# Expert weights issued by ScalarE in four pieces of 512 KB instead of by the sync engine in eight of 256 KB

## The edit

The eight issues in the sync engine's loop are dropped. ScalarE issues two halves of w1 and two of w2, three between the last copy of the own units' outputs and `copy_ctx(1)`, one behind `copy_ctx(1)`. TensorE's waits count two pieces each.

```diff
-W1_AFTER, W2_AFTER = UNITS[6:10], UNITS[10:14]
-W1_PIECE, W2_PIECE = E * HID // len(W1_AFTER), E // len(W2_AFTER)
+HALF_W1, HALF_W2 = E * HID // 2, E // 2
 # sync engine, in the loop over units:
-                if u in W1_AFTER:
-                    piece = W1_AFTER.index(u)
-                    cols = slice(piece * W1_PIECE, (piece + 1) * W1_PIECE)
-                    sp.dma_start(w1[:, cols], w1_d[:, cols]).then_inc(w1_in, 16)
-                if u in W2_AFTER:
-                    piece = W2_AFTER.index(u)
-                    experts = slice(piece * W2_PIECE, (piece + 1) * W2_PIECE)
-                    sp.dma_start(w2[:, experts, :, :], w2_d[:, experts, :, :]).then_inc(w2_in, 16)
 # TensorE:
-                    pe.wait_ge(w1_in, 16 * len(W1_AFTER))
+                    pe.wait_ge(w1_in, 16 * 2)
-                    pe.wait_ge(w2_in, 16 * len(W2_AFTER))
+                    pe.wait_ge(w2_in, 16 * 2)
 # ScalarE:
+            def load_w1(half):
+                cols = slice(half * HALF_W1, (half + 1) * HALF_W1)
+                act.dma_start(w1[:, cols], w1_d[:, cols]).then_inc(w1_in, 16)
+
+            def load_w2(half):
+                experts = slice(half * HALF_W2, (half + 1) * HALF_W2)
+                act.dma_start(w2[:, experts, :, :], w2_d[:, experts, :, :]).then_inc(w2_in, 16)
...
             copy_outputs(own[6])
             copy_outputs(own[7])
+            load_w1(0)
+            load_w1(1)
+            load_w2(0)
             copy_ctx(1)
+            load_w2(1)
             copy_out(1)
             exps(cross[0], 0)
```

## The program it belongs to

```python
x = layernorm(x + L0_attn(x, ...))             # x: 8 x 256 x 128, 16 heads of 8
x = layernorm(x + L0_xattn(x, ctx_1024, ...))  # ctx_1024: 8 x 512 x 128
x = layernorm(x + L0_ffn(x, Wg, W1, W2))       # W1: 8 x 128 x 256, W2: 8 x 256 x 128
# L0_ffn:
probs = softmax(x @ Wg); top_w, top_i = top_k(probs, 2)     # top_w divided by its sum
h = square(relu(einsum('td,edh->teh', xt, W1)))
out = einsum('te,ted->td', combine, einsum('teh,ehd->ted', h, W2))
```

## Where the time went without the edit

| | |
|---|---|
| time, median of 3 | 82.72 us (82.32 to 83.37) |
| profiled execution | 83.06 us, span of its slowest core 81.4 us |
| spans of the 8 cores | 79.4 to 81.4 us |
| TensorE busy | 71.3 us (88%) |
| VectorE busy | 57.8 us (71%) |
| ScalarE busy | 48.0 us (59%) |
| DMA | 5.05 MB, mean 62 GB/s |

### Its profile

How to read it: one execution, slowest core, us unless ns; L and a number is a source line. 1 busy time by engine, 2 the same in 40 slices (tenths; PEclk the granted TensorE clock), 3 DMA queues, 4 the chain that set the end, 5 groups by cost and what they waited for, 6 DMA issues and landing times.

```text
span 81.4 us, 2088 instructions; the slowest of 8 cores (79.4 to 81.4 us)
## 1 busy us (share of the span) xinstructions
PE 71.3 (88%) x721; PEld 48.4 (59%) x721; DVE 57.8 (71%) x134; ACT 48.0 (59%) x115; POOL 32.3 (40%) x80
## 2 busy tenths in 40 slices
PE   3999997988889797889989699999999999999900
PEld 1325755744556554644646355567589999999800
DVE  5972987876677169999586777997117894978870
ACT  1415373357277682175967496888895524779910
POOL 7895778867635427778006572001000020002000
PEclk9999999999999999999999999999999999999999
DMA  1889500064004400044150241300000000000011
GB/s 13 253 132 328 196 1 1 0 252 146 1 3 128 105 28 8 12 103 119 40 128 5 78 142 39 110 29 0 1 0 8 0 0 0 0 0 8 0 32 32
DMA packets 3593, 5.05 MB, mean 62 GB/s; under 512 B 992, under 2 KB 1504, under 8 KB 3584
## 3 DMA queue, kind: packets, MB, share of 16 engines
q1 hardware_dynamic: 3392, 4.84, 20.7%
q10 hardware_dynamic: 192, 0.08, 0.4%
HBM read 3.71 MB, written 0.13 MB: 47 GB/s over the span
## 4 chain that ended last, share of the span: by engine, by line
PE 55%; DVE 24%; issue 5%; DMA 5%; ACT 4%; POOL 3%; DVEq 0%; POOLq 0%; SPq 0%; ACTq 0%
PE ps_key L474 11%; DVE neg_max L1093 11%; PE ps_u L496 8%; PE ps_score L606 8%; PE ps_score L459 5%; DMA q_spread<-max_rows 5%; PE ps_score L429 4%; DVE acc L1158 4%; PE ps_key L620 3%; PE ps_key L576 3%; PE ps_score L620 2%; POOL probs L361 2%; PE ps_x L504 2%; ACT probs L835 2%; PE ps_x L525 1%
## 5 line engine op out<-in xcount | busy, mean ns | idle before, releaser
L1093 DVE TENSOR_REDUCE neg_max<-ps_score 128x4 fp32r<-128x2048 f32 (+2 forms) x16 | 26.0, 1626 | 6.0 <-PE ps_score L459 5.7
L835 ACT ACTIVATE probs<-ps_key 128x512 f32<-128x512 f32 x44 | 24.6, 596 | 7.6 <-PE ps_key L474 6.9
L474 PE MATMUL ps_key<-q_spread,k_cross 128*128 128x512 f32 x32 | 12.7, 460 | 0.8 <-DMA q_spread<-max_rows 0.8
L312 POOL TENSOR_TENSOR rstd<-var_eps,minus_half 128x1 f32<-128x1 f32 x5 | 2.8, 553 | 24.3 <-DVE var_eps L1115 24.1
L341 POOL TENSOR_SCALAR q_spread<-q_cross 32x128 fp32r<-32x128 f32 x32 | 9.3, 291 | 7.8 <-issue 4.3
L496 PE MATMUL ps_u<-probs,v_cross 128*32 128x128 f32 x256 | 9.9, 278 | 0.1
L606 PE MATMUL ps_score<-x2T,w 128*128 128x128 f32 x64 | 8.6, 276 | 0.0
L361 POOL TENSOR_SCALAR_AFFINE_SELECT probs<-probs 128x512 f32<-128x512 f32 x8 | 5.8, 728 | 6.6 <-ACT probs L835 6.5
L496 PEld LDWEIGHTS ps_u<-probs,v_cross 128*32 128x32 f32 x256 | 6.1, 109 | 3.6 <-issue 1.6
L474 PEld LDWEIGHTS ps_key<-q_spread,k_cross 128*128 128x128 f32 x32 | 5.5, 187 | 4.3 <-issue 1.5
L606 PEld LDWEIGHTS ps_score<-x2T,w 128*128 128x128 f32 x64 | 7.9, 192 | 0.0
(11 more groups left out here) (131 smaller groups left out, 113.1 us busy)
## 6 DMA issues: line engine op xcount, KB each, us to landing
w<-w_dram SPq DMA_DIRECT2D x8, 256.0 KB, 3.5
k_cross<-kc_hi SPq DMA_DIRECT2D x2, 256.0 KB, 2.5
cross_pack<-cross_pack_dram SPq DMA_DIRECT2D x1, 384.0 KB, 6.7
x_pack<-x_pack_dram SPq DMA_DIRECT2D x1, 256.0 KB, 3.2
ctxT_in<-ctx_dram SPq DMA_DIRECT2D x1, 256.0 KB, 6.0
w_k_cross<-w_k_cross_dram SPq DMA_DIRECT2D x1, 256.0 KB, 6.2
k_cross<-ones SPq DMA_DIRECT2D x1, 256.0 KB, 5.0
q_spread<-max_rows SPq DMA_DIRECT2D x16, 2.0 KB, 1.7
```

What stands on the lines that cost most here:

```text
L474: mm(ps_key[:, KEY_BANK[s], :], (k_cross if u.cross else k_own)[:, u.j, u.order[c] * P:(u.order[c] + 1) * P], q_spread[:, u.t, u.j, :], st ...
L835: nc.scalar.activation(probs[:, s % PROB_BUFS, :], ps_key[:, KEY_BANK[s], :], ACT.Exp, scale=SCALE)\
L1093: v.tensor_reduce(out=neg_max[:, u.n, 0:ROW:MAX_STEP], in_=ps_score[:, :, 0:u.keys], axis=AX.X, op=ALU.max, negate=True).then_inc(max_read, 1)
```

## Expected

From 30 to 46 us a loop bounds the kernel: VectorE's maxima, the sync engine's row move, TensorE's scores by key. 0.7 + 0.1 + 0.3 (slack lost by unit 10) - 0.8 = +0.3 us gave 83.0 us, range 81.9 to 84.7.

## On the chip

Change in run time: +7.5%.

The changed kernel takes 89.34 us (median of 4 runs, 88.82 to 89.94), the kernel before on the same chip 83.04 us (4 runs, 82.32 to 83.37): a ratio of 1.075, 95% interval 1.062 to 1.088. It is 6.3 us slower.

What follows compares the result with a forecast made beforehand.

Steps and rivals of the forecast that it cites:

- That the row moves are what the loads would hurt: Sync engine's moves of units 8 to 10 fall into the 2 MB load; unit 8's, late, shifts unit 10's scores.
- The price of a move under load: Unit 8's row move takes 3.4 us, as const did at the start, landing at 36.1 us, 1.3 us late.
- about half of that price: Share of unit 8's 1.3 us lateness expected to count in the kernel's time: 0.7 us.
- How long the loads fill the DMA engines: 2 MB on their way from 32 us fill the DMA engines until about 40 us, at 250 to 330 GB/s.
- unit 9 then has the slack that the shift leaves it: At unit 9's row move: the shift from unit 8's late move leaves it slack; no size of its own.
- The 0.8 us given back: TensorE's wait for the move issued at 42.09 us behind a w2 piece goes; gain up to 0.8 us.
- ScalarE's issues: Three issues before copy_ctx(1) take 1.7 us in an idle 1.58 us, costing about 0.1 us.
- The case against: If the two queues' small packets pass at once, only the gain is left: 82.0 us; no separate chance given.

## Review

### Why the prediction was wrong

**The main cause.** For each attention unit the sync engine moves a row of 2 KB (the negated maxima) that TensorE needs before it computes the unit's scores by key. The change put 2 MB of weights on their way from 31.4 us on, around and ahead of the row moves of units 8, 9 and 10. In all the kernels no row move issued while weights were in flight landed before the oldest piece ahead of it had, and under this burst the one of unit 9 took 8.66 us instead of about 1.7, and landed 0.2 us behind the last of the 2 MB. TensorE stood still for 2.26 us ahead of unit 8 and 2.81 us ahead of unit 9, its granted clock fell to 0.50, and the kernel took 89.34 us instead of 83.04, where 83.0 had been forecast. With the same loads and without these three moves it took 82.55 us, beside 82.57 us for the kernel before on the same chip (ratio 1.000, 0.996 to 1.004).

**That the row moves are what the loads would hurt: right.** The prediction named the moves of units 8 to 10, a slack of 0.4 us for the one of unit 8, and that a late move pushes the scores and maxima behind it. The slack was read 0.2 us too large: in the kernel before, the move of unit 8 lands at 34.29 us and its scores begin at 34.50 us.

**The price of a move under load: the step that failed.** The prediction took 3.4 us, from a small load at the start of the kernel that was issued 0.4 us after the first of the bulk loads, with little ahead of it. The moves took 4.6 us (unit 8) and 8.66 us (unit 9). A sample from the front of a burst says nothing of its tail. In the sum, "about half of that price", 0.7 us, stood for what was 2.6 us at unit 8 and 3.6 us more at unit 9.

**How long the loads fill the DMA engines: too short.** The prediction had 2 MB done at about 40 us, at 250 to 330 GB/s. They arrived at 176 GB/s in the mean of 32 to 44 us, and the last piece landed at 43.9 us.

**That "unit 9 then has the slack that the shift leaves it": it fell with the price.** At 3.4 us the move of unit 9 would have landed at 39.1 us, just ahead of its scores, which the lag of unit 8 would have put at 39.2 us. But it was issued at 35.38 us, when all four pieces were queued. It was the worst placed of all, and its wait came on top of unit 8's.

**The clock: missing.** No term stood for it. The clock fell to 0.50 behind TensorE's first hole, and the work from unit 9's scores to unit 10's then took 5.6 us; where it was held at 1.00 by matmuls on zeros, the same work released at the same moment took 3.4 us. About 2 us of the loss on the slowest core are this.

**The 0.8 us given back: not seen in the time.** On the profiled core the wait of 0.79 us ahead of unit 11's scores is gone, but there TensorE comes to these scores over 6 us late. Where TensorE is on time and no weight is in the sync engine's queue, with the three moves left out, that wait is gone too, and the kernel took 82.55 us beside 82.57. Nor was that wait the queue's alone. In the kernel before, the move of unit 11 was issued at 42.09 us and took 3.87 us, but the piece ahead of it had landed at 42.94 us, 3.0 us before it. One of the move's 16 packets ran only at 44.80 us, when a load of instructions (16 KB, from 42.30 us) was done after 2.52 us; in the changed kernel this move took 2.1 to 2.3 us with no weight in flight. That the instruction load held it is a reading of the trace, not tested.

**The other row moves of the kernel before.** They lost little to the pieces (at most 2.6 us instead of 1.64 among units 8 to 10, and one wait of 0.2 us on one core), because each piece was issued right behind a move. With each piece issued right ahead of its move instead, all else the same, the kernel took 5.3% longer (4.2 to 6.4%), with moves of 2.7 to 4.4 us.

**ScalarE's issues: too small, and without effect.** The three issues took 2.25 us against 1.7 forecast, because one of them took 1.39 us; `copy_ctx(1)` came some 0.45 us late against 0.1. The kernel with the three moves left out has the same issues and lost nothing.

**The case against, that a second queue lets small packets pass at once: refuted.** The Trainium skill, "DMA: Bandwidth & Descriptors", section "Issuing engines are not separate DMA queues", says that transfers started by different engines run on the same 16 DMA engines and interleave. The traces agree that they share them: over the eight cores unit 9's move took 6.1 to 8.7 us with the burst in the other queue and 6.2 to 9.6 us with it in its own. By the Trainium skill, "DMA: Bandwidth & Descriptors", section "Queues, rings and completion order", a DMA engine takes turns between queues packet by packet, which read by itself would let a small move through after a short turn. Unit 8's move with pieces of 256 KB, 2.3 us on one core, would fit that; the same move on another core (6.6 us) and unit 9's (6.6 to 8.0 us) do not, and why they had no turn earlier stays open.

**What else was ruled out.** It was not the burst as such: with the pieces spaced 6 to 8 us apart the kernel still took 89.06 us (ratio 1.065), with three moves of 3.5 to 4.8 us in its chain. Nor the piece size: with eight pieces of 256 KB unit 9's move took as long, and the kernel 90.80 us in one run. Nor ScalarE's queue: with the same burst in the sync queue the move took as long, and the kernel 92.29 us in one run, of which up to 3.5 us are a core that was late from the start. Not tried was a burst in the stretch of some 7 us between the moves of units 7 and 8, in which no move is in flight.

### What to carry to other kernels

In this kernel a small transfer that an engine waits for had to be kept out of bulk traffic, whichever queue carried the bulk. Issue a bulk piece right behind the small transfer and make it short enough to land before the next one: 256 KB in 3.5 us (the median), with moves 3 us and more apart, cost nothing that shows in the time here. To price a late transfer, count the bytes queued ahead of it, take the rate at which they arrive under this load (some 180 GB/s here, not the 250 to 330 of a good moment), and add what the wait does to TensorE's clock.

### What the hardware showed that was not expected

- A 2 KB move in the sync queue took 8.66 us behind 2 MB in ScalarE's queue, and landed 0.2 us after the last of them; on all eight cores it landed within 0.5 us of the last piece. Its packets ran at the end of that time and not all along it.
- The four pieces arrived at an uneven rate: 319, 88, 216 and 177 GB/s in neighbouring slices of 2.2 us. All eight cores load at the same moment; whether that is the reason was not tested.
- Matmuls on zeros in a wait held the granted clock at 1.00 on a core where they covered most of it (3.4 instead of 5.6 us for the work behind it). As fixed work they did not pay: where the first wait was longer the clock fell all the same, and 3.2 us of them ran when the next move had long landed. The kernel took 91.39 us.
- The length of a hole alone does not say whether the clock falls. With the pieces spaced out, one core waited 1.87 and 1.08 us, its clock fell for 3.4 us behind the first, and it needed 85.0 us; another waited 1.86 and 1.78 us, kept its clock at 1.00 and needed 83.9 us.
